# A new order of the attention and feed-forward loop on all engines, with other PSUM slots

## The edit

No operation is added, removed or moved to another engine. The order inside `body(i)` changes on TensorE, ScalarE, VectorE and GpSimd, and so do the slots that operations write to. TensorE and ScalarE now run four steps ahead in place of three. Two operations that stood together are split by others (`turn_p` in two halves of four transposes, the halves of `qkv`), and some waits move to where the new order needs them; `shift_v(p, 1)` is issued ahead of `shift_x2(p - 1)` on the DMA queue.

```diff
@@ -918,8 +918,8 @@
                 def shifts(p):
 
                     shift_v(p, 0)
+                    shift_v(p, 1)
                     shift_x2(p - 1)
-                    shift_v(p, 1)
 
                 def layer(l, more):
                     for p in range(max(2, 2)):
@@ -1038,32 +1038,32 @@
 
                 def body(i):
                     if on(i + 1):
-                        add(i + 1, 1, 0)
+                        weights(i + 1, 0, 1)
                         weights(i + 1, 0, 0)
+                    if on(i + 2):
+                        add(i + 2, 0, 0)
+                        norms(i + 2, 0, 1)
+                        add(i + 2, 0, 1)
+                        norms(i + 2, 0, 0)
+                    if on(i + 3):
+                        gather(i + 3)
                     if on(i):
                         variance(i)
+                        deviation(i)
+                    if on(i + 2):
+                        add(i + 2, 1, 1)
                     if on(i + 1):
-                        weights(i + 1, 0, 1)
-                    if on(i + 3):
-                        gather(i + 3)
-                    if on(i):
-                        deviation(i)
-                    if on(i + 2):
-                        add(i + 2, 0, 1)
+                        weights(i + 1, 1, 0)
+                    if on(i + 2):
+                        add(i + 2, 1, 0)
                     if on(i):
                         add_bias(i)
-                    if on(i + 2):
-                        add(i + 2, 0, 0)
                     if on(i + 1):
-                        table(i + 1)
                         weights(i + 1, 1, 1)
-                        weights(i + 1, 1, 0)
-                    if on(i + 2):
-                        norms(i + 2, 0, 0)
-                        norms(i + 2, 0, 1)
+                    if on(i + 2):
                         norms(i + 2, 1, 1)
-                        add(i + 2, 1, 1)
                         norms(i + 2, 1, 0)
+                        table(i + 2)
 
                 steps(pool, 3, body)
 
@@ -1077,7 +1077,7 @@
 
                 def turned_x(p, at):
 
-                    after(act, v_done, 2 * p)
+
                     act.wait_ge(xs_edge, p + 1)
                     act.wait_ge(xT_done, p + 1)
                     act.activation(xsT[0:HALF, 0:2 * P], at[0:HALF, 0:2 * P], ACT.Copy)
@@ -1102,7 +1102,8 @@
                 def copy_v(p, b, at):
                     n = 2 * p + b
                     act.wait_ge(v_done, n + 1)
-
+                    if b == 1:
+                        after(act, pv_done, n - 1)
                     after(act, vs_ready, 16 * VS_DMAS * n)
                     act.activation(V[:, b, :, :].rearrange("p e (h d) -> p e h d", h=HP),
                                    at[:, :].rearrange("p (h e d) -> p e h d", h=HP, e=2), ACT.Copy).then_inc(v_copied, 1)
@@ -1185,55 +1186,56 @@
                     ins.then_inc(gl_ready, 1)
 
                 def body(i):
-                    if on(i + 1):
-                        expo(i + 1, 1, 0)
-                        attended(i + 1, 0, slot[1])
-                    if on(i + 2):
-                        square_q(i + 2, 1, slot[0])
                     if on(i):
                         x2_last(i)
-                    if on(i + 2):
-                        copy_v(i + 2, 0, slot[2])
-                        square_k(i + 2, 1, slot[3])
+                        centred(i)
                     if on(i + 1):
-                        turned_p(i + 1, 1, slot[1])
-                    if on(i + 2):
-                        k_edge(i + 2, 0)
+                        turned_p(i + 1, 1, slot[3])
+                    if on(i + 2):
+                        expo(i + 2, 0, 1)
+                    if on(i + 3):
+                        turned_x(i + 3, slot[0])
+                    if on(i + 2):
+                        expo(i + 2, 0, 0)
                     if on(i):
                         affine(i, slot[1])
+                    if on(i + 2):
+                        copy_v(i + 2, 1, slot[2])
+                    if on(i + 1):
+                        attended(i + 1, 1, slot[3])
+                    if on(i + 3):
+                        square_k(i + 3, 0, slot[1])
+                    if on(i + 2):
+                        turned_k(i + 2, 1, slot[2])
+                    if on(i + 3):
+                        square_q(i + 3, 0, slot[0])
                     act.preload_act_table(ACT.Gelu)
-                    if on(i + 3):
-                        x_edge(i + 3)
-                    if on(i + 1):
-                        attended(i + 1, 1, slot[0])
-                    if on(i + 2):
-                        turned_q(i + 2, 0, slot[1])
+                    if on(i + 2):
+                        turned_q(i + 2, 1, slot[2])
+                        k_edge(i + 2, 1)
+                    if on(i + 3):
+                        square_k(i + 3, 1, slot[0])
+                    if on(i + 2):
+                        turned_p(i + 2, 0, slot[3])
                     if on(i):
-                        gated(i, slot[2])
-                    if on(i + 2):
-                        turned_k(i + 2, 0, slot[0])
+                        gated(i, slot[3])
                     act.preload_act_table(ACT.Exp)
-                    if on(i + 3):
-                        turned_x(i + 3, slot[3])
-                    if on(i + 2):
-                        expo(i + 2, 0, 0)
-                        expo(i + 2, 0, 1)
-                        copy_v(i + 2, 1, slot[0])
-                        turned_k(i + 2, 1, slot[3])
-                    if on(i + 3):
-                        square_k(i + 3, 0, slot[2])
-                    if on(i + 2):
-                        k_edge(i + 2, 1)
-                        turned_q(i + 2, 1, slot[0])
-                        turned_p(i + 2, 0, slot[1])
-                    if on(i + 3):
-                        square_q(i + 3, 0, slot[3])
-                    if on(i + 1):
-                        centred(i + 1)
                     if on(i + 2):
                         expo(i + 2, 1, 1)
-
-                steps(act, 3, body)
+                    if on(i + 3):
+                        k_edge(i + 3, 0)
+                    if on(i + 2):
+                        attended(i + 2, 0, slot[2])
+                        expo(i + 2, 1, 0)
+                    if on(i + 3):
+                        square_q(i + 3, 1, slot[1])
+                        turned_k(i + 3, 0, slot[2])
+                        turned_q(i + 3, 0, slot[0])
+                        copy_v(i + 3, 0, slot[3])
+                    if on(i + 4):
+                        x_edge(i + 4)
+
+                steps(act, 4, body)
 
             @block.vector
             def _(dve):
@@ -1272,7 +1274,7 @@
                 def sums(p, b, which):
                     n = 2 * p + b
                     h = slice(HEADS * which, HEADS * which + HEADS)
-                    if ((1, 0), (0, 1))[which][b]:
+                    if ((1, 0), (1, 0))[which][b]:
                         dve.wait_ge((sq_q, sq_k)[which], n + 1)
                     dve.tensor_reduce(ss[:, b, h, 0], squares[:, which, :].rearrange("p (h d) -> p h d", d=HD),
                                       AX_X, ALU.add).then_inc((ssq_sum, ssk_sum)[which], 1)
@@ -1287,7 +1289,7 @@
                 def normed(p, b, which):
                     n = 2 * p + b
                     dve.wait_ge((rq_done, rk_done)[which], n + 1)
-                    if ((0, 1), (0, 1))[which][b]:
+                    if ((0, 0), (1, 0))[which][b]:
                         dve.wait_ge((uq_done, uk_done)[which], n + 1)
                     at = qk[:, b, which, :].rearrange("p (h d) -> p h d", d=HD)
                     dve.tensor_tensor(out=at, in0=at,
@@ -1300,7 +1302,7 @@
 
                 def row_max(p, b, g, at):
 
-                    if g == 0:
+                    if g == (1, 0)[b]:
                         dve.wait_ge(S_done, 2 * p + b + 1)
                     m = mx[:, b, HP * g:HP * g + HP].rearrange("p (c h) -> p c h", c=NC)
                     dve.tensor_reduce(m, of_half(at, g), AX_X, ALU.max).then_inc(mx_done[g], 1)
@@ -1377,68 +1379,74 @@
 
                 def body(i):
                     if on(i + 1):
-                        totals(i + 1, 1, 1)
                         inverse(i + 1, 1, 1)
-                        totals(i + 1, 1, 0)
-                    if on(i + 2):
-                        floor(i + 2, 0, 0)
+                    if on(i + 2):
+                        sums(i + 2, 1, 1)
+                        floor(i + 2, 1, 0)
+                        floor(i + 2, 1, 1)
+                        row_max(i + 2, 0, 1, slot[0])
+                        row_max(i + 2, 0, 0, slot[0])
+                        less_max(i + 2, 0, 1, slot[0])
+                        less_max(i + 2, 0, 0, slot[0])
                     if on(i + 1):
-                        inverse(i + 1, 1, 0)
-                    if on(i + 2):
```

(304 more changed lines are left out.)

12 lines of the change are left out of this document (1 added, 11 removed).

## The computation

```python
for i in range(6):                               # DEPTH
    x = attn_layer(shift_tokens(x), ...) + x
    x = ffn_layer(shift_tokens(x), ...) + x

def attn_layer(x, Wqkv, qs, ksc, Wo):            # 16 heads of 64
    q, k, v = split(x @ Wqkv)
    q = l2norm(q) * qs;  k = l2norm(k) * ksc
    q = q*cos*scale + rotate_half(q)*sin*scale   # and k with 1/scale
    out = local_attention(q, k, v)               # windows of 32 queries, 64 keys
    return out @ Wo

def ffn_layer(x, g, bln, W1, b1, W2, b2):
    a, gate = split(layernorm(x) @ W1 + b1)      # 341 wide each
    return a * gelu(gate) @ W2 + b2
```

## The kernel as it stood

| | before |
|---|---|
| time, median of 3 (lowest to highest) | 1766.84 us (1765.43 to 1767.2) |
| the profiled execution: its time | 1766.66 us |
| its span in the profile | 1764.9 us |
| mean granted TensorE clock | 0.973 |
| TensorE matmul busy | 1668.1 us (95%) |
| VectorE busy | 1527.8 us (87%) |
| GpSimd busy | 1376.5 us (78%) |
| ScalarE busy | 1262.7 us (72%) |

### Profiler output for the unedited kernel

One profiled execution on the slowest core, in us unless ns is written; L12 is line 12 of the kernel. 1 busy time (PEld: TensorE's weight loads), 2 busy tenths in 40 slices (PEclk: granted clock), 3 DMA queues, 4 the chain that ended last, 5 costly groups with the idle time before them and its releaser, 6 DMA issues. The chain is left out here.

```text
span 1764.9 us, 79004 instructions
## 1 busy us (share of the span) xinstructions
PE 1668.1 (95%) x32896; PEld 1248.0 (71%) x32896; DVE 1527.8 (87%) x2578; ACT 1262.7 (72%) x1928; POOL 1376.5 (78%) x957
## 2 busy tenths in 40 slices
PE   4888799999999999999999999999999999999995
PEld 3565467677777777777777777777777777777764
DVE  3887778789998998999989999899998999989982
ACT  2766467668777787777877778777787777877764
POOL 2311688789889898898988989889898898988970
PEclk7999799999999999999999999999999999999997
DMA  5000122122222222222222222222322222211221
GB/s 137 1 1 2 37 60 60 47 66 61 51 76 59 67 61 56 62 68 67 61 55 52 71 75 61 54 59 55 85 61 53 59 62 68 66 45 48 56 57 50
DMA packets 90313, 101.10 MB, mean 57 GB/s; under 512 B 33426, under 2 KB 48400, under 8 KB 90000
## 3 DMA queue, kind: packets, MB, share of 16 engines
q1 hardware_dynamic: 90256, 100.29, 22.3%
HBM read 20.54 MB, written 1.05 MB: 12 GB/s over the span
## 5 line engine op out<-in xcount | busy, mean ns | idle before, releaser
L1483 PE MATMUL slot<-wqkv,xsT 128*128 (+1 forms) x1152 | 579.2, 619 | 6.5 <-ACT xsT L1084 3.5
L983 POOL TENSOR_TENSOR rnorm<-ssm,minus_half 128x16 f32<-128x16 f32 x192 | 554.8, 2905 | 26.1 <-DVE ssm L1284 25.9
L976 POOL TENSOR_TENSOR qk<-qk,qk_sin 128x1024 f32<-128x1024 f32 x192 | 454.2, 2366 | 24.8 <-DVE qk_sin L1267 24.8
L1029 POOL TENSOR_TENSOR probs<-probs,rtotal 128x512 f32<-128x512 f32 x192 | 198.1, 1042 | 159.4 <-DVE rtotal L1328 159.4
L1483 PEld LDWEIGHTS slot<-wqkv,xsT 128*128 128x128 f32 x1152 | 193.5, 194 | 164.2 <-issue 148.8
L1259 DVE TENSOR_TENSOR qk<-slot,rot_l 128x1024 f32<-128x1024 f32 x192 | 233.8, 1218 | 39.5 <-ACT squares L1094 17.7
L1293 DVE TENSOR_TENSOR qk<-qk,rnorm 128x1024 f32<-128x1024 f32 x192 | 233.6, 1217 | 1.2 <-POOL qk L976 1.2
L1267 DVE TENSOR_TENSOR qk_sin<-slot,rot_l 128x1024 f32<-128x1024 f32 x192 | 233.1, 1214 | 0.0
L1277 DVE TENSOR_REDUCE ss<-squares 128x16 f32<-128x1024 f32 x192 | 229.9, 1198 | 1.6 <-ACT squares L1094 1.1
L1544 PE MATMUL slot<-PT,Vw 64*64 64x32 f32 x9216 | 202.6, 221 | 9.2 <-issue 9.1
L1544 PEld LDWEIGHTS slot<-PT,Vw 64*64 64x64 f32 x9216 | 191.1, 136 | 20.9 <-issue 16.5
(11 more groups left out here) (149 smaller groups left out, 3132.5 us busy)
## 6 DMA issues: line engine op xcount, KB each, us to landing
Vw<-V SPq DMA_DIRECT2D x384, 128.0 KB
Vw<-V SPq DMA_DIRECT2D x384, 64.0 KB
wqkv<-in_L_ffn_Wqkv SPq DMA_DIRECT2D x30, 256.0 KB
wo<-in_L_ffn_Wo SPq DMA_DIRECT2D x24, 128.0 KB
xs<-x SPq DMA_DIRECT2D x48, 56.0 KB
w<-in_L_ffn_W SPq DMA_DIRECT2D x6, 341.0 KB, 3.2
wqkv<-in_L_ffn_Wqkv SPq DMA_DIRECT2D x1, 1536.0 KB
qk<-in_L_attn_x SPq DMA_DIRECT2D x4, 256.0 KB, 3.0
```

The source lines that it names most:

```text
L976: pool.tensor_tensor(out=qk[:, b, which, :], in0=qk[:, b, which, :], in1=qk_sin[:, which, :], op=ALU.add).then_inc((uq_done, uk_done)[whic ...
L983: pool.tensor_tensor(out=rnorm[:, b, h], in0=ssm[:, b, h], in1=minus_half[:, h], op=ALU.pow).then_inc((rq_done, rk_done)[which], 1)
L1029: pool.tensor_tensor(out=pr, in0=pr, in1=rtotal[:, b, HP * g:HP * g + HP].unsqueeze(2) .to_broadcast([P, HP, KEYS]), op=ALU.mult).then_inc ...
L1483: mm = pe.matmul(at[:, BANK * h:BANK * h + BANK], xsT[:, b * P:(b + 1) * P], w, start=True, stop=True)
```

## On the chip

Run time stayed within half a per cent, up by 0.36%.

| | before | changed |
|---|---|---|
| time, median of 9 runs each (lowest to highest) | 1765.03 us (1758.14 to 1767.2) | 1771.07 us (1765.1 to 1775.88) |
| ratio to the kernel before, 95% interval | | 1.0036 (1.0019 to 1.0052) |
| span of the profiled execution | 1764.9 us | 1768.8 us |
| mean granted TensorE clock in it | 0.973 | 0.976 |

A forecast was written before the change was run, and what follows sets the result against it. The prediction took TensorE, full in the steady loop, to bound the kernel, and summed 1766.84 - 9 (joints) + 6 (tight places) + 6 (fill and drain) to about 1770 us, range 1750 to 1792.

The forecast's parts named there:

- the joints: TensorE's gaps between groups, perhaps 0.5 us a step; a better order might save 0.1 to 0.3 us, entered as -9 us.
- fill and drain: Pipeline start and end: TensorE begins four steps ahead, leaving it idle 4 to 8 us more, entered as +6 us.
- TensorE sets the pace: Steady loop: TensorE busy 316.00 of 316 us, about 31.6 us a step; no order can take out much.
- Two tight places: scores(0) and weigh(1) have about 1.3 and 0.9 us of TensorE work to cover a 1.02 us ScalarE copy; +6 us.
- the exception: At weigh(1): 0.2 to 0.3 us a step lacking, unless turn_x and turn_xc (0.2 us each) cover it.

## Review

### Why the prediction was right in direction and time, and wrong in two terms

The forecast was 1770 us, slower by 0.2%; the kernel takes 1771.07 us, slower by 0.36%. Its ground was right. Of the three terms of its sum one came out near its size and two missed in opposite directions, the joints by 4 to 7 us and fill and drain by about 9; that the sum lands 1 us from the measured time is luck.

**TensorE sets the pace: right.** It is busy for 315.88 of 316 us in the steady loop after the change, 316.00 before. With the same operations on it, an order can change only what lies between its groups, and that is what changed: 31.56 us a step before, 31.70 after.

**"A better order might save 0.1 to 0.3 us a step of joints; -9 us in all": wrong.** The wait that it started from did go: ahead of the qkv product that needs ScalarE's copy of the inputs, widen took 1.42 us before, 0.125 beyond its bare 1.295, and the qkv half behind it 0.10 more than usual; neither excess is left there. But the prediction didn't look at what the new list puts next to what. The products on 64-row tiles (two scores, two weigh) stood in three runs before, since scores(1) and weigh(0) adjoined; the new order puts three full-array groups between them, so there are four runs. By the starts in the two traces entering and leaving these runs cost 0.53 us a step before and 0.71 after. Splitting just that pair in the kernel before, with no other edit, made a qkv half of 1.06 us out of one of 0.86 and the step 31.68 us, though not the kernel slower (ratio 0.9999, 0.9978 to 1.0021; its fill was 8.7 us shorter in the profiled execution); splitting in three places made the step 32.59 us and the kernel 2.2% slower (1.0187 to 1.0252), of which the three joints are 0.58 us a step. So the fourth run took back most of what the removed wait gave: 0.04 us a step was saved, 0.10 with an excess in the qkv run that also went, which is 2 to 5 us in all in place of 9. And the step had 0.8 us of joints and waits before the change, not 0.5.

**"Two tight places, +6 us": about the right size, on partly wrong places.** The places were scores(0) and weigh(1), each with little TensorE work to cover a ScalarE copy. For scores(0), behind turn_q and narrow, nothing is lost to a wait (narrow takes 1.433 us, 0.094 over its bare length, which is the price of entering a tiled run). weigh(1) does wait for ScalarE's copy, but 0.075 us and not 0.2 to 0.3, as turn_x and turn_xc cover most of it; the forecast had named that as the exception. A wait of 0.072 us that the prediction hadn't listed stands at weigh(0), which shares a slot with scores(1) and so needs VectorE to have read it. Moving a VectorE operation of 0.17 us out of that read's way took this wait away: the step went from 31.70 to 31.64 us and the kernel to 1767.1 us (ratio to the kernel before 1.0019 in place of 1.0036, with intervals that overlap). The two sum to 0.14 us a step, 7 us in 47 steps. Two further excesses, 0.07 us behind scores(1) and 0.04 behind weigh(1), stand where TensorE's register instructions for a qkv group end just ahead of it; their cause stays open.

**"Fill and drain, +6 us": wrong in sum.** The pipeline did get longer, as forecast: the first step ends 17.2 us later. But in the profiled executions fill and drain together are 2.8 us shorter (+7.2 and -10.0): the last three steps take 60.4 us in place of 70.4, likely because a longer pipeline has less work of each pair left for them. The fill is helped by the clock: between 170 and 370 us it stood at half for 44 us in the first profile of the kernel before, 38 in its second and 24 in the changed kernel, which is at most 7 to 10 us that the changed kernel does not lose (half of the difference). In the drain it is the other way, 24 us before and 34 after.

**The main cause of the measured outcome** is the steady step, 0.145 us longer: 5.8 us over the 41 middle steps and 6.8 over 47, beside the 6.0 us between the medians. It is longer because the new order's fourth run of tiled products (0.18 us) and its new waits and excesses (0.25 us) together outweigh the wait and the excess that it removed (0.28 us). Its account, from the starts of TensorE's groups (us a step):

| | before | changed | difference |
|---|---|---|---|
| entering and leaving runs of tiled products | 0.53 (three) | 0.71 (four) | +0.18 |
| wait of qkv for the transposed inputs, with the slower group behind it | 0.22 | 0 | -0.22 |
| excess in the run of qkv products (likely a wait for slot 2) | 0.06 | 0 | -0.06 |
| waits ahead of weigh(1) and weigh(0) | 0 | 0.14 | +0.14 |
| behind scores(1), cause open | 0 | 0.07 | +0.07 |
| behind weigh(1), cause open | 0 | 0.04 | +0.04 |
| sum | 0.81 | 0.96 | +0.15 |

What each row is worth is measured; that the whole difference is the fourth run would be too much said, since the new waits weigh nearly as much and the old wait's removal pays for either. Tried on the chip were the run of tiled products (by adding it to the kernel before) and one wait (by taking it from the changed kernel). Taking the fourth run out of the changed kernel by putting weigh(0) behind scores(1) gave a step of 33.67 us and 1873.01 us in all, because narrow then waited 1.8 us for a ScalarE copy; so it isn't shown that the changed kernel without its fourth run would be as fast as the one before. How the 6 us of the medians divide between steps, fill and drain was measured in single executions only.

### What to carry to other kernels

Where one engine is full, a new order of its list is judged by its neighbours: count how many runs of tiled products it makes and which hand-overs have less work between them than they need, each from the starts of groups, as "busy" shows neither. Where tiled products must be split, split between two groups of them (0.19 us) and not inside one (0.32). Before a group is moved to cover one wait, see what else it covers where it stands: the output projection of tile 0, moved behind two other groups in the changed kernel, took away a wait of 0.075 us and brought one of 1.30 (1825.03 us). And a change of 0.1 us in a loop of 48 steps is read from the distance between steps in the trace, most of which repeat within hundredths, and not from the total, which spread by 9 to 13 us over the runs of the kernel before.

### What the runs showed of the hardware that had not been expected

- TensorE pays about 0.19 us for each run of products on part of the array between full-array groups: 0.09 in, 0.06 to 0.10 out, shown by the single split (1.056 in place of 0.861 us for the qkv half in between) and again by three splits (0.58 us). Where a split cut a group of such products in two, it cost 0.13 us more, 0.32 in all.
- Where products of 64*32 and 64*64 adjoin, 0.146 us pass from the last of the one to the first of the other, the same as to a full-array product, against 0.015 from product to product inside weigh. Only the 0.19 us are saved by adjoining.
- A full-array group right behind a wait costs another 0.10 us, as it does behind a run of tiled products: in the kernel before, the qkv half behind the wait for the transposed inputs took 0.958 us in place of 0.861, and behind scores 0.962. For four transposes it is 0.06 in both cases (0.492 us in place of 0.436 behind scores, and behind the 1.1 us wait for GpSimd).
- TensorE's granted clock fell to 0.5 in the fill, between 240 and 370 us for stretches of 3.4 or 6.8 us, while TensorE was busy for 87 to 96% of the 100 us windows; with orders that differ little the falls differ (17 and 10 us in sum in two profiles of the kernel before, 6.8 with one group moved, none in the changed kernel). In the steady loop, where TensorE was full, the clock stayed at 1.00.
